# Small attentions of layers 3 and 4: later weighing, constant matmuls in the fill, units in pairs, later keys zeroed on POOL

**Trace summary.** How to read it: one execution, slowest core, us unless ns; L and a number is a source line. 1 busy time by engine, 2 the same in 40 slices (tenths; PEclk the granted TensorE clock), 3 DMA queues, 4 the chain that set the end, 5 groups by cost and what they waited for, 6 DMA issues and landing times. The chain is left out here.

```text
span 3238.1 us, 36695 instructions
## 1 busy us (share of the span) xinstructions
PE 2272.4 (70%) x13227; PEld 1527.1 (47%) x13278; DVE 1847.2 (57%) x3530; ACT 1093.3 (34%) x2201; POOL 797.2 (25%) x773
## 2 busy tenths in 40 slices
PE   4467763399995677774413678887899968785737
PEld 1233322167763677662301344444788845544424
DVE  6677876634444454444687744443455554495377
ACT  1334441355542333331022233333344434202422
POOL 0122230056554555552233000000222210000020
PEclk7655556699997999997755768888899988796879
DMA  2000000000001444421010000002000000000000
GB/s 94 0 1 1 1 1 18 8 22 19 19 8 43 154 143 140 137 93 41 0 39 1 32 2 3 2 2 86 1 1 1 1 1 2 11 30 1 2 31 13
DMA packets 39747, 97.68 MB, mean 30 GB/s; under 512 B 4880, under 2 KB 17680, under 8 KB 38288
## 3 DMA queue, kind: packets, MB, share of 16 engines
q1 hardware_dynamic: 38032, 91.13, 8.4%
q0 software_dynamic: 1536, 4.20, 0.4%
HBM read 83.31 MB, written 11.01 MB: 29 GB/s over the span
## 5 line engine op out<-in xcount | busy, mean ns | idle before, releaser
L1746 POOL TENSOR_SCALAR l0f_probs<-l0f_probs,l0f_tot 128x128 f32<-128x128 f32 (+1 forms) x256 | 190.4, 762 | 133.0 <-DVE l0f_tot L1700 132.9
L1285 DVE TENSOR_REDUCE l2a_a_max<-ps 128x6 f32<-128x768 f32 x128 | 120.5, 956 | 119.9 <-PE ps L1142 119.2
L1968 PE MATMUL ps<-l0f_xh,l0f_wh 128*128 128x256 f32 x480 | 144.6, 301 | 45.0 <-issue 23.4
L2080 POOL TENSOR_TENSOR l0f_wl<-l0f_raw,l0f_wh 128x1024 fp32r<-128x1024 f32 x60 | 141.7, 2374 | 18.7 <-ACT l0f_wh L2005 18.6
L1969 PE MATMUL ps<-l0f_xl,l0f_wh 128*128 128x256 f32 x480 | 136.2, 284 | 0.0
L1970 PE MATMUL ps<-l0f_xh,l0f_wl 128*128 128x256 f32 x480 | 136.1, 284 | 0.0
L1630 ACT ACTIVATE l0f_probs<-ps,l0f_neg 128x128 f32<-128x128 f32 (+1 forms) x256 | 104.3, 424 | 87.5 <-DVE l0f_neg L1690 87.5
L2908 POOL TENSOR_TENSOR l2x_probs<-l2x_probs,l2x_rc 128x512 f32<-128x512 f32 x64 | 66.5, 1039 | 264.0 <-DVE l2x_rc L2823 264.0
L612 POOL TENSOR_TENSOR l0x_y<-l0x_y,l0x_hc 128x512 f32<-128x512 f32 x64 | 79.7, 1266 | 202.9 <-DVE l0x_hc L603 202.9
L612 POOL TENSOR_TENSOR l1x_y<-l1x_y,l1x_hc 128x512 f32<-128x512 f32 x64 | 80.8, 1284 | 158.9 <-DVE l1x_hc L603 158.9
L587 DVE TENSOR_TENSOR l1x_dBu<-l1x_du,ps 128x512 f32<-128x512 f32 x64 | 41.1, 684 | 136.5 <-remote 132.1
(11 more groups left out here) (788 smaller groups left out, 6199.4 us busy)
## 6 DMA issues: line engine op xcount, KB each, us to landing
l0f_raw<-in_e_l0f SPq DMA_DIRECT2D x60, 512.0 KB, 3.7
l0f_raw_d<-in_e_l0f SPq DMA_DIRECT2D x60, 256.0 KB, 3.7
scratch_rows<-zero SPq DMA_DIRECT2D x1, 3840.0 KB, 18.9
l0f_xb<-scratch_rows SPq DMA_DIRECT2D x15, 256.0 KB, 4.3
scratch_results<-l0f_yb SPq DMA_DIRECT2D x15, 256.0 KB, 4.5
l0f_slab<-in_g_l0f SPq DMA_DIRECT2D x8, 448.0 KB, 3.4
l1f_raw<-in_w_l1f SPq DMA_DIRECT2D x1, 3072.0 KB, 10.0
l2f_ew<-in_e_l2f SPq DMA_DIRECT2D x8, 384.0 KB, 2.9
```

Source lines behind the costliest of these rows:

```text
L1285: dve.tensor_reduce(M[:, 2 * half:2 * half + 2, j, :], src.rearrange("p a (c n) -> p a c n", c=NB_), AX.X, ALU.max).then_inc(*unit_max.tick())
L1746: last = pool.tensor_scalar(pr[:, u % 3, a, r], pr[:, u % 3, a, r], tot[:, u % 3, qt, a:a + 1], None, ALU.mult)
L1968: pe.matmul(out, hi, xh[:, j % 2, c, :], start=c == 0, stop=False)
L2080: pool.tensor_tensor(wl[:, n % 2, :], raw[:, n % 4, :], wh[:, n % 2, :].bitcast(F32), ALU.subtract).then_inc(*w_lo.tick())
```

**Timings so far.**

| what | value |
|---|---|
| time, median of three runs | 3247.25 us (3245.66 to 3250.9) |
| profiled execution: time, span | 3239.43 us, 3238.1 us |
| busy: PE, PEld, DVE, ACT, POOL | 2272.4, 1527.1, 1847.2, 1093.3, 797.2 us |
| layer 3's attention behind its fill, 1880 to 2210 us | 330 us for eight batches, PE busy 283.09 us, granted clock 0.81 |
| layer 3's second attention behind its fill, 2693 to 2770 us | 77 us for four batches, PE busy 68.49 us, clock 0.87 |
| layer 4's attention behind its fill, 2980 to 3062 us | 82 us for four batches, PE busy 57.92 us, clock 0.76 |

**Computes.**

```python
# layer 3, attention: 32 heads of 8 dimensions, two score maps s1, s2 (so 8 passes over 256 tokens)
s1 = jnp.einsum('bhqd,bhkd->bhqk', q1, k1) * scale + causal
...
a1 = jax.nn.softmax(s1.astype(jnp.float32), axis=-1).astype(q1.dtype)
...
aw = a1 - lam_full * a2
attn = jnp.einsum('bhqk,bhkd->bhqd', aw, v) * (1.0 - LAMBDA_INIT)
# layer 3, attention in the feed-forward block: 16 heads of 16
scores = jnp.where(causal[None, None], scores, jnp.finfo(scores.dtype).min)
probs = jax.nn.softmax(scores, axis=-1)
out = jnp.einsum('bhqk,bkhd->bqhd', probs, v).reshape(b, s, H)
# layer 4, attention: 16 heads of 16, one key head
scores = jnp.einsum('bhqd,bkd->bhqk', q, k) * SCALE
attn = jax.nn.softmax(scores.astype(jnp.float32), axis=-1).astype(q.dtype)
out = jnp.einsum('bhqk,bkd->bhqd', attn, v)
```

**Patch.**

- Scores, exponents and all that follows them in a batch are put LEAD steps later (3 in layer 3's first attention, 2 in the others) than the units and turned heads. The row maxima are still made at step NC-2, so more steps lie between them and the first score that needs them.
- While the pipeline fills (no score to compute yet), each step issues three bf16 matmuls of the identity with 512 columns of constants into the idle score banks: 27 x 3 in the first attention, 14 x 3 in the second, 18 x 3 in the third.
- Units go in pairs: the matmuls of two units, then the masks of both. A pair waits for both halves of the bank ring. Within a step, weighing and transposing back now come ahead of the units; weighing comes one step later in the causal attentions.
- The key-by-query scores get no mask. Instead POOL sets the exponentials of later keys to zero by a selection, of 512 columns in the first two steps of an octet and 1024 in the third; weighing waits for POOL. The probabilities are laid out anew for this, and POOL's copies of heads are woven between the selections.

```diff
...
+    def warm(self, bank, n):
+        for _ in range(n):
+            self.pe.matmul(bank, self.identb, self.kb[:, 0:512], start=True, stop=True)
...
-    NC = NO * SPO
+    NC, LEAD = NO * SPO, 3 if PAR == 4 else 2
+    LAST, LAG = NC - 2, 2 if causal else 1
...
-    rows = k.sig("max_rows", 16)
+    rows, kept = k.sig("max_rows", 16), k.sig("probs_kept")
     def turns_at(s):
-        return [i for i in range(NT_) if min(2 + i * max(1, (NC - 3) // NT_), NC - 1) == s]
+        return [i for i in range(NT_) if min(LEAD + i * max(1, (NC - 1 - LEAD) // NT_), NC - 1) == s]
     def units_at(s):
-        return [u for u in range(NU) if u * (NC - 2) // NU == s]
+        return [u for u in range(NU) if u // 2 * LAST // (NU // 2) == s]
-    STEPS = [(it, s) for it in range(NB2 + 2) for s in range(NC)]
+    STEPS = [divmod(i, NC) for i in range((NB2 + 2) * NC + LEAD)]
-    for it, s in STEPS + [(NB2 + 2, t) for t in range(4)]:
-        n = (it - 2) * NC + s
+    for it, s in [divmod(i, NC) for i in range((NB2 + 2) * NC + LEAD + 4)]:
+        n = (it - 2) * NC + s - LEAD
         if it < NB2:
+        uses += [("weigh", O, 0) for O in octet_at(n, LAG)] + [("back", O, 0) for O in octet_at(n, LAG + 1)]
         if 0 <= it - 1 < NB2:
-            uses += [("unit", it - 1, u) for u in units_at(s)] + ([("rows", it - 1, 0)] if s == NC - 2 else [])
-        uses += [("weigh", O, 0) for O in octet_at(n, 1)] + [("back", O, 0) for O in octet_at(n, 2)]
+            uses += [("unit", it - 1, u) for u in units_at(s)] + ([("rows", it - 1, 0)] if s == LAST else [])
...
-        PT, oT4, rinv = sb("probs", [P, 2, 2, 2, 4, S]), sb("oT4", [P, 2, 2, S]), sb("rinv", [P, 2, 2, 2, 4])
+        PT, oT4, rinv = sb("probs", [P, 2, 2, 4, 2, S]), sb("oT4", [P, 2, 2, S]), sb("rinv", [P, 2, 2, 2, 4])
...
-            def unit(b, u):
-                z, (j, half) = b % 3, hs.units[u]
-                banks = ring("unit", b, u)
-                if u == 0:
+            def pair(b, us):
+                z = b % 3
+                if us[0] == 0:
                     pe.wait_ge(*t_sb(NT_ * (b + 1)))
-                pe.wait_ge(*ring_free("unit", b, u))
+                for u in us:
+                    pe.wait_ge(*ring_free("unit", b, u))
                 for qt in range(2):
                     w = P if causal and qt == 0 else S
                     at = qt * (P if causal else S)
-                    for a in range(2):
-                        r = hs.rows(2 * half + a, K)
-                        last = pe.matmul(banks[:, a, at:at + w], QT[z][r, j, qt * P:(qt + 1) * P], KT[z][r, hs.kj(j), 0:w],
-                                         start=qt == 0, stop=not causal and qt == 1)
+                    for u in us:
+                        j, half = hs.units[u]
+                        for a in range(2):
+                            r = hs.rows(2 * half + a, K)
+                            last = pe.matmul(ring("unit", b, u)[:, a, at:at + w], QT[z][r, j, qt * P:(qt + 1) * P], KT[z][r, hs.kj(j), 0:w],
+                                             start=qt == 0, stop=not causal and qt == 1)
+                        if qt == 1 and not causal:
+                            last.then_inc(*unit_ps.tick())
                 if causal:
-                    for a in range(2):
-                        diagonal = banks[:, a, :].rearrange("p (q n) -> p q n", n=S)[:, :, 0:P]
-                        last = pe.matmul(diagonal, k.identb, k.mask_qk.unsqueeze(1).to_broadcast([P, 2, P]), start=False, stop=True)
-                last.then_inc(*unit_ps.tick())
+                    for u in us:
+                        for a in range(2):
+                            diagonal = ring("unit", b, u)[:, a, :].rearrange("p (q n) -> p q n", n=S)[:, :, 0:P]
+                            last = pe.matmul(diagonal, k.identb, k.mask_qk.unsqueeze(1).to_broadcast([P, 2, P]), start=False, stop=True)
+                        last.then_inc(*unit_ps.tick())
             def turn_rows(b):
                 banks = ring("rows", b, 0)
...
                     for a in range(2):
                         r, bank = hs.rows(2 * half + a, K + 2), ps[:, 4 + 2 * (n % 2) + a, :]
                         last = pe.matmul(bank[:, i * w:(i + step) * w], KT[z][r, hs.kj(js[i]), kt * P:(kt + 1) * P],
-                                         QT[z][r, js[i]:js[i] + step, q0:q0 + w], start=i == 0, stop=not causal and i + step == len(js))
-                if causal:
-                    for a in range(2):
-                        diagonal = ps[:, 4 + 2 * (n % 2) + a, :].rearrange("p (j n) -> p j n", n=w)[:, :, 0:P]
-                        last = pe.matmul(diagonal, k.identb, k.mask_kq.unsqueeze(1).to_broadcast([P, len(js), P]), start=False, stop=True)
+                                         QT[z][r, js[i]:js[i] + step, q0:q0 + w], start=i == 0, stop=i + step == len(js))
                 last.then_inc(*scored.tick())
...
-                pe.wait_ge(*weighed(SPO * (O + 1)))
+                pe.wait_ge(*(kept if causal else weighed)(SPO * (O + 1)))
                 pe.wait_ge(*ring_free("weigh", O, 0))
                 for a in range(2):
...
                             last = pe.matmul(banks[32 * g:32 * g + 32, a, q0:S], vv[:, hs.values(b, kt), hs.value(4 * m + g, 2 * half + a), :],
-                                             PT[:, O % 2, a, kt, g, q0:S], start=kt == 0, stop=kt == 1, tile_position=(0, 32 * g))
+                                             PT[:, O % 2, kt, g, a, q0:S], start=kt == 0, stop=kt == 1, tile_position=(0, 32 * g))
...
             for it, s in STEPS:
-                n = (it - 2) * NC + s
+                n = (it - 2) * NC + s - LEAD
                 if n >= 0:
                     score(n)
+                else:
+                    k.warm(ps[:, 4 + s % 4, :], 3)
                 if it < NB2:
                     for i in turns_at(s):
                         turn(it, i)
+                for O in octet_at(n, LAG):
+                    weigh(O)
+                for O in octet_at(n, LAG + 1):
+                    back(O)
                 if 0 <= it - 1 < NB2:
-                    for u in units_at(s):
-                        unit(it - 1, u)
-                    if s == NC - 2:
+                    us = units_at(s)
+                    for i in range(0, len(us), 2):
+                        pair(it - 1, us[i:i + 2])
+                    if s == LAST:
                         turn_rows(it - 1)
-                for O in octet_at(n, 1):
+            for n in TAIL:
+                for O in octet_at(n, LAG):
                     weigh(O)
-                for O in octet_at(n, 2):
-                    back(O)
...
         def at_act():
...
-                    act.activation(PT[:, O % 2, :, 1, :, P:S], banks.rearrange("p a (j s) -> p a j s", s=P), ACT.Exp, scale=scale).then_inc(*weighed.tick())
+                    act.activation(PT[:, O % 2, 1, :, :, P:S].rearrange("p j a s -> p a j s"), banks.rearrange("p a (j s) -> p a j s", s=P), ACT.Exp, scale=scale).then_inc(*weighed.tick())
                 else:
-                    act.activation(PT[:, O % 2, :, kt, 2 * p:2 * p + 2, :].rearrange("p a j s -> p a (j s)"), banks, ACT.Exp, scale=scale).then_inc(*weighed.tick())
+                    act.activation(PT[:, O % 2, kt, 2 * p:2 * p + 2, :, :].rearrange("p j a s -> p a j s"), banks.rearrange("p a (j s) -> p a j s", s=S), ACT.Exp, scale=scale).then_inc(*weighed.tick())
...
         def at_dve():
...
             for it, s in STEPS:
-                n = (it - 2) * NC + s
+                n = (it - 2) * NC + s - LEAD
                 if it < NB2 and s < 2:
                     low(it, s)
+                for O in octet_at(n, LAG + 1):
+                    normalise(O)
                 if 0 <= it - 1 < NB2:
                     for u in units_at(s):
                         largest(it - 1, u)
-                    if s == NC - 2:
+                    if s == LAST:
                         if causal:
                             join(it - 1)
                         split_rows(it - 1)
-                for O in octet_at(n, 2):
+            for n in TAIL:
+                for O in octet_at(n, LAG + 1):
                     normalise(O)
         def at_pool():
-            for b in range(NB2):
-                for is_q in range(2):
-                    st, at = (sq, 2 * hd) if is_q else (sk, hd)
-                    pool.wait_ge(*hi_ok(2 * b + is_q + 1))
-                    pool.tensor_copy(st[:, :, :, at:at + hd].bitcast(F32), st[:, :, :, 0:hd].bitcast(F32)).then_inc(*dup_ok.tick())
+            def keep(n):
+                O, (kt, p) = n // SPO, hs.parts[n % SPO]
+                js, q = (slice(0, 4), slice(P, S)) if p is None else (slice(2 * p, 2 * p + 2), slice(0, P))
+                pool.wait_ge(*weighed(n + 1))
+                part = PT[:, O % 2, kt, js, :, q].rearrange("p j a s -> p (j a) s")
```

(49 more changed lines are left out.)

**Forecast.** TensorE was taken to set the pace in the attentions. Gains of 64 us and about 12 us in layer 3's two attentions, about 16 us in layer 4 and 5 us in the fill sum to 97 us: 3150 us, between 3100 and 3205.

**After the run.** Slower: a run takes 0.58% more time than it did.

The changed kernel takes 3266.61 us (median of five runs, 3265.62 to 3268.34) against 3248.1 us before: ratio 1.0058, 95% interval 1.0047 to 1.0069. It is 18.5 us slower, where 3150 us was forecast. Beside the experiments the kernel before took 3244.4 and 3246.28 us, so times from different series compare to some 4 us.

A forecast was written before the change was run, and what follows sets the result against it.

The forecast's parts named there:

- the clock would stay at 1.00 once the waits for the row maxima were covered: Layer 3's first attention: full granted clock in the 13 us after each former wait, 5.7 us gained per batch.
- the pairs would cost their wait alone: Layer 3's first attention: 6 us per batch taken back for two reductions of 0.956 us and a copy or normalisation.
- the forecast for layer 3's first attention: 14 us per batch from waits, clock and masks; less 6 us for pairs, net 8 us, 64 us over eight batches.
- A later start of the scores covers the DMA of the row maxima: Layer 3's first attention: scores two or three steps later save 4.6 us of wait and 5.7 us of clock per batch.
- Masks taken off TensorE: Key-by-query scores, layer 3's first attention: some 4 of the masks' 6.3 us per batch lie on the path and go.
- POOL's selection as the main risk: POOL's zeroing, priced at a copy's 1.1 us per 512 columns: about 20 us per batch, which fits beside TensorE.
- The strongest way to a slower end: Selection costs three copies, POOL takes 60 us per batch instead of 41, adding 152 us: near 3385 us; slower overall 0.06.
- Constant matmuls hidden in the fill: Pipeline fills: 177 constant matmuls of 0.414 us each hide in the waits and gain 5 us through a higher clock.

**Why the prediction was wrong.**

The forecast was 3150 us, faster by 97 us; measured were 3266.61 us, slower by 18.5 us. The main cause of the slower time is the joint wait of a pair of units (a unit: the query-by-key scores of two heads) for both halves of the PSUM bank ring. With units issued singly, each waiting for its own half, and everything else of the change kept, the kernel took 3153.02 us; with nothing but the joint wait put back into that, 3277.84 us.

- **The step that failed: the clock would stay at 1.00 once the waits for the row maxima were covered, and the pairs would cost their wait alone, 6 us per batch in layer 3's first attention.** The wait was sized about right: behind the fill of that attention TensorE stood 50.5 us ahead of the unit matmuls with pairs and 6.1 us with single units, a difference of 5.6 us per batch over eight. The condition on the clock was wrong. The sum added the gaps of the pairs in one term and in another counted a clock that these very gaps lower: it came to 0.61 on average, below the 0.81 before. Without the pairs' gaps it was not 1.00 either, but 0.78 with single units and 0.91 with the later start alone. With the joint wait alone put onto single units it fell from 0.78 to 0.64. With constant matmuls in the gaps, pairs and joint waits kept, it was 0.95 and the kernel took 3181.75 us, 84.9 us less than the changed one, though TensorE had more to do. How the 113.6 us that pairs cost against single units divide into wait and clock is not shown.
- **What it made of the sum.** Without the pairs the forecast for layer 3's first attention was 14 us per batch, 112 us in eight; with single units it went from 377.9 to 316.4 us, 61.5 us less, at a clock of 0.78. Pairs took it to 384.7 us, 68.3 us more, 8.5 us per batch instead of 6. So of the 70.8 us between forecast (64 us less) and result (6.8 us more), 50.5 are gains that did not come and 20.3 the pairs. That single units took 3153.02 us, close to the forecast 3150 us, is luck: the forecast had the pairs' price in it.
- **A later start of the scores covers the DMA of the row maxima: right in kind, too large in size.** Alone on the kernel before it gave 3181.0 us. Layer 3's first attention shrank from 377.9 to 325.4 us, 6.6 us per batch, where 4.6 of wait and 5.7 of clock were forecast: the waits went (31.9 to 1.1 us), but the clock rose only from 0.81 to 0.91. Beyond these 30.8 us of waits, at most 21.7 us or 2.7 per batch are left for the clock.
- **Masks taken off TensorE save some 4 us per batch: not separated, and too large as far as the runs show.** Single units with the rest of the change are 28 us faster than the later start alone (3153.02 against 3181.0); this holds masks, order, constants and POOL together. In layer 3's first attention, where about 32 us were forecast for the masks in eight batches, all these parts together came to 9.0 us (325.4 to 316.4), while the clock fell from 0.91 to 0.78. Which part took the clock down there was not tried.
- **POOL's selection as the main risk: it was none.** It was priced at a copy's 1.1 us for 512 columns and took 0.636 us (1.093 us for 1024). TensorE's weight loads waited 1.9 us for it in layer 3's first attention. The strongest way to a slower end was sought at the wrong engine.
- **Constant matmuls hidden in the fill, 5 us of gain: borne out with single units.** From the clearing of the stacked keys to the first exponential, the three attentions took 42.4, 29.6 and 26.3 us with them, against 42.3, 32.5 and 28.3 us with the later start alone: 4.8 us less. The first gained nothing, though its clock was 0.97 instead of 0.54; with pairs it took 46.8 us.

The trace before already held a warning: from 1850 to 1870 us, while the pipeline of layer 3's first attention fills and units alternate with reductions, TensorE was busy 18.15 us of 20 by the records, with one wait of 1.3 us, and the clock stood at 0.50 throughout.

```profile
1850.00:1860.00 10.00, 10.00 (x49) 5.86 (x48) 6.21 (x7) 1.01 (x1) 0.00 (x0) 0.50 0.01 2
1860.00:1870.00 10.00, 8.15 (x38) 4.36 (x36) 5.92 (x9) 1.01 (x1) 0.00 (x0) 0.50 0.00 0
```

The Trainium skill, "TensorE: Matmul & The Clock Gate", Part 1, puts it so that the default state is throttled and activity releases the throttle; the run with constants in the gaps agrees, 0.95 against 0.61. The stretch just shown does not: busy by the records, it stayed at 0.50.

What stays open: how short or rare the gaps must be, and what besides gaps holds the clock down. A 20 us stretch of the changed kernel with TensorE busy 16.62 us of 20 ran at 0.54, one of the run with constants, busy 16.18 us of 20, at 1.00, and single units with few waits reached only 0.78. The busy share does not tell these apart. Constants also raised the clock of that fill from 0.54 to 0.97, where TensorE waited only 6.8 us of 42 without them, so by itself their run does not show that filling gaps is what counts. That the gaps lower the clock rests on the joint wait put back alone, 0.78 to 0.64.

**What to carry to other kernels.**

Where buffers are used in a ring, each piece of work should wait only for its own buffer: a wait for two of two takes away the overlap that the ring was made for, here 124.8 us (3153.02 to 3277.84). On TensorE, price a gap twice, once as time and once as the clock of the work around it; many gaps below 2 us cost more here (113.6 us with pairs) than a few of 5 us (63.4 us, 3244.4 to 3181.0 with the later start alone). A sum that assumes the full clock has to ask which new waits its other terms bring.

**What the hardware showed.**

Extra matmuls without a result, put into the gaps ahead of the pairs, made the changed kernel 84.9 us faster (3266.61 to 3181.75 us); the clock of layer 3's first attention rose with them from 0.61 to 0.95.

A subtraction of VectorE on two SBUF operands (128x128, the low part of the keys) took 292 ns in the median before and 626 ns after. After the change, the three ahead of any selection took 0.27 to 0.29 us and the five that began inside one of POOL's selections 0.62 to 0.63 us; with the later start alone, which has no selections, none of the eight took over 0.29 us. The timeline of the changed kernel shows one of them (second line) beginning inside a selection:

```profile
1967.70 0.64 POOL L1349 TENSOR_SCALAR_AFFINE_SELECT l2a_a_probs<-l2a_a_probs 128x512 f32<-128x512 f32 x1 [2.34 <-ACT l2a_a_probs L1260]
1967.86 0.62 DVE L1288 TENSOR_TENSOR l2a_a_sk<-l2a_k,l2a_a_sk 128x128 fp32r<-128x128 f32 x1 [4.55 <-ACT l2a_a_sk L1238]
```

The Trainium skill, "GPSIMD Engine Reference", Specifications, says that GpSimd shares SBUF interfaces with VectorE and that instructions with two SBUF inputs contend; the trace agrees, though a selection without the rest of the change was not run. It concerns five short instructions and not the result.
